# Later norm, later routing and a three-slot distance in the dense chain of a fused attention and expert stage

**Profiler page.** One profiled execution on the slowest core, in us unless ns is written; L12 is line 12 of the kernel. 1 busy time (PEld: TensorE's weight loads), 2 busy tenths in 40 slices (PEclk: granted clock), 3 DMA queues, 4 the chain that ended last, 5 costly groups with the idle time before them and its releaser, 6 DMA issues. The chain is left out here.

```text
span 1682.5 us, 27987 instructions
## 1 busy us (share of the span) xinstructions
PE 1379.6 (82%) x8368; PEld 1219.2 (72%) x8369; DVE 826.5 (49%) x2197; ACT 702.0 (42%) x1428; POOL 601.7 (36%) x938
## 2 busy tenths in 40 slices
PE   1699999983099939999999993578888888888987
PEld 1699888883078838888888882467877777787886
DVE  3577666663245462222222222565655555565543
ACT  0355444441033342323222221336655565565553
POOL 1466667674500011111111103444444444443222
PEclk7799878895589979999999996679999999999999
DMA  3112222111383211111111115111211111121111
GB/s 85 49 55 78 55 60 63 52 54 45 118 307 102 73 51 42 50 50 50 50 48 46 49 42 147 39 29 48 83 61 51 57 52 51 51 85 36 35 35 67
DMA packets 98435, 109.38 MB, mean 65 GB/s; under 512 B 29760, under 2 KB 85757, under 8 KB 96285
## 3 DMA queue, kind: packets, MB, share of 16 engines
q1 hardware_dynamic: 86253, 77.53, 15.1%
q0 software_dynamic: 12080, 30.59, 5.8%
HBM read 77.05 MB, written 30.71 MB: 64 GB/s over the span
## 5 line engine op out<-in xcount | busy, mean ns | idle before, releaser
L1353 POOL DMA_INDIRECT expert_x<-xn_scratch,expert_ids x72 | 71.5, 993 | 451.2 <-DMA expert_ids<-table_scratch 213.4
L1796 POOL TENSOR_TENSOR fused_act_h<-fused_act_h,fused_gates_all 128x256 f32<-128x256 f32 x128 | 93.1, 735 | 233.3 <-ACT fused_act_h L2134 220.2
L123 PE MATMUL fused_y_ps<-fused_W,fused_h_parts 128*128 128x256 f32 x288 | 92.0, 319 | 64.1 <-DVE fused_h_parts L2390 54.4
L1405 PE MATMUL expert_y_ps<-expert_w,expert_gatedT 128*128 x576 | 136.3, 380 | 1.0 <-DVE expert_y L1473 1.0
L123 PE MATMUL expert_h_ps<-expert_w_hi,expert_xT 128*128 x288 | 121.0, 420 | 0.0
L123 PEld LDWEIGHTS fused_y_ps<-fused_W,fused_h_parts 128*128 128x128 f32 x288 | 55.9, 194 | 82.7 <-DVE fused_h_parts L2390 70.8
L124 PE MATMUL expert_h_ps<-expert_w_lo,expert_xT 128*128 x288 | 114.4, 397 | 0.0
L125 PE MATMUL expert_h_ps<-expert_w_hi,expert_xT 128*128 x288 | 114.3, 397 | 0.0
L1405 PEld LDWEIGHTS expert_y_ps<-expert_w,expert_gatedT 128*128 128x128 f32 x576 | 103.8, 190 | 12.5 <-issue 1.4
L1477 DVE TENSOR_TENSOR expert_xT<-expert_x_ps,expert_xT 128x256 fp32r<-128x256 f32 x72 | 30.6, 425 | 159.0 <-ACT expert_xT L1435 159.0
L1466 DVE TENSOR_TENSOR expert_gated<-expert_h_ps,expert_act_h 128x512 f32<-128x512 f32 x72 | 49.8, 692 | 116.3 <-PE expert_h_ps L125 116.3
(11 more groups left out here) (308 smaller groups left out, 4246.3 us busy)
## 6 DMA issues: line engine op xcount, KB each, us to landing
fused_gates_all<-gatesT_scratch SPq DMA_DIRECT2D x16, 1024.0 KB, 4.9
y_scratch<-expert_y SPq DMA_DIRECT2D x72, 128.0 KB, 1.9
expert_w_lo<-in_L_ffn_ew POOLq DMA_DIRECT2D x16, 512.0 KB, 17.3
cross_x<-in_x SPq DMA_DIRECT2D x32, 128.0 KB, 2.2
cross_x_again<-in_x SPq DMA_DIRECT2D x32, 128.0 KB, 2.1
x_scratch<-cross_x SPq DMA_DIRECT2D x32, 128.0 KB, 1.8
xn_scratch<-cross_xn SPq DMA_DIRECT2D x32, 128.0 KB, 2.1
xn1T_scratch<-cross_xn1T SPq DMA_DIRECT2D x32, 128.0 KB
```

Of the source, the lines that this page charges most:

```text
L123: pe.matmul(out, left[0], right[0], start=start, stop=False, skip_group_check=True)
L1353: pool.indirect_dma_start(out=x[:, i, :], out_offset=None, in_=k.xn[:, :], in_offset=bass.IndirectOffsetOnAxis(ap=ids[:, i:i + 1], axis=0) ...
L1405: mm = pe.matmul(y_ps[:, i, 0:D], gatedT[:, i, c * P:(c + 1) * P], w3[:, bass.ds(expert * (H0 // P * D) + c * D, D)], start=(c == 0), stop ...
L1796: pool.tensor_tensor(act_h[:, i, :], act_h[:, i, :], gates_all[:, (m % 2 * E + e) * PAIR:(m % 2 * E + e + 1) * PAIR], ALU.mult).then_inc(g ...
```

**Timings so far.**

| what | us |
|---|---|
| median of 3 runs | 1669.07 |
| profiled execution, its own time | 1684.73 |
| profiled execution, its span | 1682.5 |
| PE busy in the span | 1379.6 (82%) |
| PEld busy | 1219.2 (72%) |
| DVE busy | 826.5 (49%) |
| ACT busy | 702.0 (42%) |
| POOL busy | 601.7 (36%) |

**Computes.**

```python
def _L1_xattn_ref(hidden_states, memory_state, q_w, k_w, norm_w, gate_w, gate_b):
    normed = _rmsnorm(hidden_states, norm_w)
    v_pool = jnp.concatenate([normed, memory_state], axis=1)
    q = jnp.einsum('bsh,oh->bso', normed, q_w)
    k = jnp.einsum('bth,oh->bto', v_pool, k_w)
    logits = jnp.einsum('bsd,btd->bst', q, k) * scale
    ...
    attn = jax.nn.softmax(logits, axis=-1)
    h_tilde = jnp.einsum('bst,bth->bsh', attn, v_pool)
    alpha = jax.nn.sigmoid(jnp.einsum('bsh,oh->bso', hidden_states, gate_w) + gate_b)
    return (1.0 - alpha) * hidden_states + alpha * h_tilde

def _L1_ffn_ref(x, gate_W, W1, b1, W2, b2, Ws1, bs1, Ws2, bs2, route_scale):
    scores = jax.nn.sigmoid(x @ gate_W) * route_scale
    topk_scores, topk_idx = jax.lax.top_k(scores, K)
    topk_w = topk_scores / topk_scores.sum(-1, keepdims=True)
    gate_full = jnp.einsum('bsk,bske->bse', topk_w, onehot)
    h = jax.nn.gelu(jnp.einsum('bsd,edh->bseh', x, W1) + b1, approximate=False)
    y = jnp.einsum('bseh,ehd->bsed', h, W2) + b2
    expert_out = jnp.einsum('bse,bsed->bsd', gate_full, y)
    shared = jax.nn.gelu(x @ Ws1 + bs1, approximate=False) @ Ws2 + bs2
    return expert_out + shared
...
x = x + jnp.tanh(g_xattn[1]) * _L1_xattn_ref(_layernorm(x, axis=-1), ctx_1024, ...)
x = x + jnp.tanh(g_ffn[1]) * _L1_ffn_ref(_layernorm(x, axis=-1), ...)
```

**Change tried.** It has three parts. First, `product` of a unit stands three slots behind its `hidden` rather than two (`BEHIND`), with three buffers rather than two for the hidden rows and their halves. Second, the norm of the combined rows moves to later places in the lists: on GpSimd `rstd_x2` behind all five weighings (and `rstd_x3` ahead of the gather), on ScalarE `normalise` behind the first gelu, on VectorE `rms_norm` behind `difference`; `route` goes to the end of VectorE's step. Third, the turns of a tile and the copies that follow them stand one place later between the slots.

```diff
+        BEHIND = 3
...
-        act_h = s.sb("act_h", [P, 2, PAIR])
-        h_parts = [s.sb(f"h_parts{i}", [P, 2, PAIR], F32R) for i in range(2)]
+        act_h = s.sb("act_h", [P, BEHIND, PAIR])
+        h_parts = [s.sb(f"h_parts{i}", [P, BEHIND, PAIR], F32R) for i in range(2)]
...
 # GpSimd, body
+                t = tile(st, 7)
+                if t is not None:
+                    rstd_x3(t)
                 t = tile(st, 0)
                 if t is not None:
                     gather(t)
-                t = tile(st, 7)
-                if t is not None:
-                    rstd_x3(t)
-                weigh(st, 0)
-                weigh(st, 1)
+                for j in range(SLOTS):
+                    weigh(st, j)
                 t = tile(st, 1)
                 if t is not None:
                     rstd_x2(t)
-                weigh(st, 2)
-                weigh(st, 3)
-                weigh(st, 4)
...
 # TensorE
-                if g >= 2:
-                    product(g - 2)
+                if g >= BEHIND:
+                    product(g - BEHIND)
...
 # TensorE, body
                 dense(st, 0)
-                t = tile(st, 2)
-                if t is not None:
-                    turn_h(t)
                 t = tile(st, 3)
                 if t is not None:
                     gate(t)
                 dense(st, 1)
                 t = tile(st, 2)
                 if t is not None:
-                    turn_n(t)
+                    turn_h(t)
                 t = tile(st, 5)
                 if t is not None:
                     turn_probs(t, 0)
                 dense(st, 2)
+                t = tile(st, 2)
+                if t is not None:
+                    turn_n(t)
...
+                dense(st, 3)
                 t = tile(st, 7)
                 if t is not None:
                     turn_x3(t)
-                dense(st, 3)
...
 # ScalarE, body
-                t = tile(st, 2)
-                if t is not None:
-                    normalise(t)
...
                 gelu(st, 0)
                 t = tile(st, 2)
                 if t is not None:
-                    turned_h_hi(t)
+                    normalise(t)
...
 # VectorE, split_h
-                if g is not None and g >= UNITS and g % UNITS == 1:
+                if g is not None and g >= UNITS and g % UNITS == BEHIND - 1:
                     add(g // UNITS - 1)
...
 # VectorE, body
                 t = tile(st, 5)
                 if t is not None:
                     row_max(t)
-                t = tile(st, 2)
-                if t is not None:
-                    rms_norm(t)
                 t = tile(st, 6)
                 if t is not None:
                     difference(t)
                 t = tile(st, 2)
                 if t is not None:
-                    turned_h_lo(t)
+                    rms_norm(t)
                 split_h(st, 0)
...
+                split_h(st, 3)
+                t = tile(st, 7)
+                if t is not None:
+                    turned_x3_lo(t)
+                split_h(st, 4)
+                t = tile(st, 7)
+                if t is not None:
+                    copy_glogits(t)
                 t = tile(st, 8)
                 if t is not None and t % 2:
                     route(t)
-                t = tile(st, 7)
-                if t is not None:
-                    turned_x3_lo(t)
-                split_h(st, 3)
-                split_h(st, 4)
-                t = tile(st, 7)
-                if t is not None:
-                    copy_glogits(t)
```

More of the change, by code:

```diff
@@ L1581, in causal_and_dense @@
         W2_raw = gates_all[:, X * KD * H1:2 * E * PAIR].rearrange("p (e n) -> p e n", n=D)
-        W2_raw_last = act_h
+        W2_raw_last = act_h[:, 0:2, :]
         LATER = 2 * E * PAIR // D - X
@@ L1653, in slot @@
             g = (st - DENSE) * SLOTS + j
-            return g if 0 <= g < PAIRS * UNITS + 2 else None
+            return g if 0 <= g < PAIRS * UNITS + BEHIND else None
         def hidden_count(g):
@@ L1791, in weigh @@
                 m, e = g // UNITS, g % UNITS - 1
-                i = (hidden_count(g) - 1) % 2
+                i = (hidden_count(g) - 1) % BEHIND
                 if e == 0:
@@ L1967, in product @@
                         mm = three_passes(pe, y_ps[:, j * D:(j + 1) * D],
-                                          [part[:, (n - 1) % 2, j * P:(j + 1) * P] for part in h_parts],
+                                          [part[:, (n - 1) % BEHIND, j * P:(j + 1) * P] for part in h_parts],
                                           [part[:, e, :] for part in W2],
@@ L2131, in gelu @@
                     act.wait_ge(hid_done, n)
-                    if n > 2:
-                        act.wait_ge(h_lo, n - 2)
-                    act.activation(act_h[:, (n - 1) % 2, :], hid_ps[:, 0:PAIR], ACT.Gelu, bias=b1[:, e:e + 1]
+                    if n > BEHIND:
+                        act.wait_ge(h_lo, n - BEHIND)
+                    act.activation(act_h[:, (n - 1) % BEHIND, :], hid_ps[:, 0:PAIR], ACT.Gelu, bias=b1[:, e:e + 1]
                                    ).then_inc(gelu_ready, 1)
@@ L2142, in gelu @@
                         act.wait_ge(gelu_ready, n)
-                    if n > 2:
-                        act.wait_ge(y_done, product_count(n - 2))
-                    act.activation(h_parts[0][:, (n - 1) % 2, :], act_h[:, (n - 1) % 2, :], ACT.Copy
+                    if n > BEHIND:
+                        act.wait_ge(y_done, product_count(n - BEHIND))
+                    act.activation(h_parts[0][:, (n - 1) % BEHIND, :], act_h[:, (n - 1) % BEHIND, :], ACT.Copy
                                    ).then_inc(h_hi, 1)
             def body(st):
-                t = tile(st, 2)
-                if t is not None:
-                    normalise(t)
                 t = tile(st, 5)
@@ L2170, in body @@
                 if t is not None:
-                    n_hi(t)
+                    turned_h_hi(t)
                 t = tile(st, 5)
@@ L2175, in body @@
                 gelu(st, 2)
+                t = tile(st, 2)
+                if t is not None:
+                    n_hi(t)
                 t = tile(st, 3)
@@ L2181, in body @@
                     copy_probsT(t, 1)
+                gelu(st, 3)
                 t = tile(st, 7)
@@ L2184, in body @@
                     turned_x3(t)
-                gelu(st, 3)
                 t = tile(st, 9)
@@ L2205, in body @@
                     act.activation(W2[0][:, 0:LATER, :], W2_raw, ACT.Copy).then_inc(W_hi, 1)
-                    act.activation(W2[0][:, LATER:X, :], W2_raw_last[:, :, :], ACT.Copy).then_inc(W_hi, 1)
+                    act.activation(W2[0][:, LATER:X, :], W2_raw_last, ACT.Copy).then_inc(W_hi, 1)
             act.wait_ge(gate_loaded, 16)
@@ L2389, in split_h @@
                     dve.wait_ge(h_hi, n)
-                    dve.tensor_tensor(h_parts[1][:, (n - 1) % 2, :], act_h[:, (n - 1) % 2, :],
-                                      h_parts[0][:, (n - 1) % 2, :].bitcast(F32), ALU.subtract).then_inc(h_lo, 1)
-                if g is not None and g >= UNITS and g % UNITS == 1:
+                    dve.tensor_tensor(h_parts[1][:, (n - 1) % BEHIND, :], act_h[:, (n - 1) % BEHIND, :],
+                                      h_parts[0][:, (n - 1) % BEHIND, :].bitcast(F32), ALU.subtract).then_inc(h_lo, 1)
+                if g is not None and g >= UNITS and g % UNITS == BEHIND - 1:
                     add(g // UNITS - 1)
@@ L2419, in body @@
                     add_gate_b(t)
+                split_h(st, 1)
                 t = tile(st, 2)
                 if t is not None:
-                    n_lo(t)
-                split_h(st, 1)
+                    turned_h_lo(t)
                 t = tile(st, 1)
@@ L2427, in body @@
                 split_h(st, 2)
+                t = tile(st, 2)
+                if t is not None:
+                    n_lo(t)
                 t = tile(st, 3)
@@ L2430, in body @@
                     queries_lo(t)
-                t = tile(st, 8)
-                if t is not None and t % 2:
-                    route(t)
+                split_h(st, 3)
                 t = tile(st, 7)
@@ L2441, in body @@
                     copy_glogits(t)
+                t = tile(st, 8)
+                if t is not None and t % 2:
+                    route(t)
                 t = tile(st, 4)
@@ L2466, in body @@
                                       W2[0][:, 0:LATER, :].bitcast(F32), ALU.subtract).then_inc(W_lo, 1)
-                    dve.tensor_tensor(W2[1][:, LATER:X, :], W2_raw_last[:, :, :],
+                    dve.tensor_tensor(W2[1][:, LATER:X, :], W2_raw_last,
                                       W2[0][:, LATER:X, :].bitcast(F32), ALU.subtract).then_inc(W_lo, 1)
```

**Estimate beforehand.** TensorE was taken to set the pace, with only its idle 13% to be had. From 1669 us, 38 and 4 us of waits came off and 1 us of drain was added: 1628 us, range 1605 to 1655.

**Outcome.** Faster: a run takes 3.4% less time than it did.

The kernel became faster: 1610.71 us (median of 4 runs, 1606.03 to 1620.09) against 1667.46 us (median of 4 runs before, 1660.45 to 1679.53). The ratio is 0.9659 with a 95% interval of 0.9586 to 0.9732, a gain of 56.8 us between the medians.

A forecast was written before the change was run, and what follows sets the result against it.

The forecast's parts named there:

- a slot 2 to 3 us: Before each unit's second dense product: one slot more, some 2 to 3 us, covers a delay of 2.15 us.
- TensorE sets the pace: Where causal tiles and dense chain share steps: TensorE is busy 129.96 and 131.26 of 150 us; only gaps can go.
- the wait for the low half: TensorE before the second dense product, waiting for VectorE's low half of hidden rows: 38 of 47.4 us would go.
- the wait for the emptied bank: TensorE before the second dense product, waiting for the add that empties its bank: 4 of 8.9 us would go.
- the norm's new place: GpSimd's norm of the combined row goes behind all five weighings, with the extra slot, against TensorE's 2.15 us wait.
- The waits in the sum: TensorE's two waits before the second dense product: 38 us and 4 us taken as gone.
- a longer drain: The longer drain costs one slot's products, 1 to 2 us, entered in the sum as 1 us.
- TensorE's work was put down as fixed: Shared steps of causal tiles and dense chain: the same number of TensorE products is left; most work cannot shorten.
- The rival: VectorE stands with the norm before the first split: about 3 us in some 22 steps, about 1690 us; slower chance 0.06.

**Why the prediction was right, and where its sum was too small.**

The measured time, 1610.71 us, lies in the range of 1605 to 1655 us and on the side that was forecast; the likeliest value, 1628 us, was 17 us too high.

**The main cause.** The gain comes from the third slot between a unit's two products, carried by a third buffer; the new order of the lists adds nothing to it that was measured. With the old order of every list kept and only the slot and the buffers added, the kernel took 1603.33 us, a ratio of 0.9605 against 0.9659 for the whole change. In its trace GpSimd still waits 51.8 us for the moments of the norm between two weighings; TensorE, which waited 47.4 us before for the low half of a unit's weighed hidden rows, has 0.9 us of that wait left in the whole trace, because it comes back for a unit a slot later. Three buffers with the old distance gained nothing (1.0028), and the slot with the two old buffers gave 0.9744. The prediction gave a slot 2 to 3 us; the 16 middle steps with five slots each took 296.9 us before the change and 252.7 us after it, so that a slot with all that stands in it is about 3.7 and 3.2 us (estimates), over the longest wait of 2.2 us.

**That TensorE sets the pace, and the wait for the low half fills its gaps: right.** That wait went from 47.4 us to 0.4 us, and TensorE's share of the middle steps from 87% to 96%.

**That half of the wait for the emptied bank would stay: right.** It went from 8.9 us to 5.0 us.

**That the norm's new place is part of the gain: only with two slots.** The prediction let the later norm and the third slot stand together as the cause. All the new places with two slots as before gain 2.1% (1633.27 us), the slot in the old order gains 4.0%, and both together no more than the slot alone (3.4%). Moving the norm on GpSimd and nothing else gained 0.5%: the product still waited 40.0 us, and ScalarE waited 27.4 us for the norm at the head of its next step. With the third slot, the new order's 16 middle steps take 252.7 us and the old order's 253.8 us.

**The waits in the sum: right in total, in part by luck.** The prediction took 42 us of waits as gone: four fifths of the 47.4 us, 38, and 4 of the 8.9 us. From the first start of the difference (`diff`) of the sixth tile to that of the 32nd, TensorE's idle time, the length less its busy time, fell from 59.3 to 17.3 us, by 42.0 us (before first, then after):

```profile
1144.49:1617.84 473.35, 414.04 (x2753) 375.63 (x2752) 276.37 (x815) 281.07 (x602) 190.84 (x354) 0.96 0.16 53
```

```profile
1134.63:1542.55 407.92, 390.62 (x2747) 362.23 (x2746) 291.18 (x817) 278.51 (x603) 195.45 (x354) 0.99 0.18 62
```

Two errors nearly cancel in this: the first wait went nearly whole and not by four fifths, and 10.2 us of new waits came up that the sum did not have (7.0, 1.7 and 1.5 us, for a gelu and two copies).

**The mis-sized terms.** With 1 us for a longer drain the sum made a gain of 41 us; 56.8 us were measured. The drain does not show: from the 32nd tile to the end it is 63.9 us against 64.7 us. Two things were left out, with opposite signs. First, TensorE's work was put down as fixed because the number of products is the same. It is the same (1714 in the 16 middle steps), but their busy time fell, by 16.0 us in these steps and by 23.4 us from the sixth to the 32nd tile. About half of the 16.0 us is the granted clock, which as a mean of stretches at 1.2 and at 2.4 GHz is 0.96 of full speed in those steps before and 0.99 after (258.15 x 0.96 / 0.99 is 250.3 us, an estimate of 7.8 us). The kernel with the norm moved on GpSimd alone bears this out: with most of the old wait for the low half (40.0 us) and a clock of 0.99, 16 steps have 250.69 us of busy time for 1715 products. The rest was not separated. A part of it may be how a product is shown: the first pass behind the 2.15 us wait is shown with 0.39 us, first passes right behind other dense products mostly with 0.28 us, and the first passes of the second product fell from a mean of 320 ns to 293 ns. The Trainium skill, "Perfetto Trace Analysis", section "Identifying the Most-Contended Engine", says that the busy share of products does not tell well how near TensorE is to its limit, since they are pipelined; the trace agrees in so far as 16.0 us of "busy" time went with the number of products unchanged.

Second, the first steps became longer by 8.2 us. The three kernels with the new order (the whole change, the one with two slots, and the one with the norm put back between the weighings) all need 78 to 79 us from the first to the sixth tile, and the kernels with the old order 69 to 70 us. The chain of waits in one of these steps, of the whole change and then of the old order with three slots (start, length, what), shows the piece:

```profile
1070.40 0.50 DVE fused_diff L2275
...
1073.31 0.43 DVE fused_z L2317
1074.09 0.37 ACT fused_hT L2061
1074.83 0.48 DVE fused_part L2251
...
1076.95 0.68 PE fused_turn_ps L1822 x2
```

```profile
1088.46 0.49 DVE fused_diff L2278
...
1090.97 0.39 DVE fused_hT L2301
1091.37 0.34 DVE fused_z L2320
...
1093.02 0.68 PE fused_turn_ps L1825 x2
```

From the difference to the turn of the layer's output it is 6.55 us in the new order and 4.56 us in the old: the turned rows' copy (`hT`) now comes behind the gate's add (`z`), and the combined rows (`part`) stand ahead of the next turn. In these steps no dense work lies between the slots, so that a later place is a later end.

**The rival did not come about.** It said that VectorE, standing with the norm ahead of the first split, would wait for ScalarE, so that about 3 us came up in each of some 22 steps and the time was about 1690 us. In the trace after, that wait comes to 3.9 us in all, in 6 steps.

**What to carry to other kernels.**

When an engine that sets the pace waits again and again for a chain of others, first try to let it come back a turn later, with one buffer more: that took the wait away whole without touching what caused the delay (1603.33 us), while three buffers alone did nothing (1.0028) and a slot without the buffer gave about two thirds (0.9744 against 0.9605). Reordering the lists to shorten the chain was half as good (0.9793) and has costs where the pipeline is not yet full (8.2 us here); if both are at hand, time the distance by itself before adding the order. A place in a list also decides what stands behind a wait: with three slots and the norm left between the weighings, the kernel took 1637.07 us with all the other new places and 1603.33 us with the old ones, 34 us less, the 8 us of the first steps included; the trace of the first shows other copies held up behind the weighed unit's.

**What the runs showed of the hardware.**

ScalarE carries out its list in order: in the new order with the norm put back between the weighings, a copy that waits 1.53 us for GpSimd holds up the copies of a tile that TensorE had turned 1.1 us before that copy began, and TensorE waits 1.45 us behind them. The Trainium skill, "PSUM — Partial Sum Buffer", section "Engine vs sequencer instructions", says that the queues of ScalarE, VectorE and GpSimd are strictly first in, first out; this trace agrees.

The Trainium skill, "Perfetto Trace Analysis", section "Optimization Strategy", says that a bubble which comes again and again can mean too few buffers. Here the bubble came in step after step, up to 2.2 us long, and buffers alone left it: from 1180 to 1640 us it is 46.9 us with three buffers and two slots, against 47.4 us before. So the runs do not bear that cause out in this kernel; the buffer was of use only once the slot was there (0.9605 with it, 0.9744 without).

The granted clock of the middle steps is 0.95 to 0.96 in the two slowest kernels (the one before, and the one with three buffers and two slots) and 0.98 to 1.00 in the others. It isn't simply the product's wait that lowers it: with 40.0 us of that wait left, the kernel with the norm moved on GpSimd alone had 0.99. In the kernel before, the clock stood at 0.86 to 0.94 in some steps and at 1.00 in others. What decides it stays open.
